# Six early adjacency conversions, and layer-2 products moved to later positions in five blocks

**Trace summary.** The page is one execution under the profiler, slowest core; times in us unless marked ns, Lnnn a source line. Parts: engine busy times, 40 slices in busy tenths (PEclk is TensorE's granted clock), DMA queues, the critical chain, the costliest instruction groups (busy, mean ns, idle before and its releaser), DMA issues.

```text
span 1304.4 us, 33507 instructions
## 1 busy us (share of the span) xinstructions
PE 1234.8 (95%) x14800; PEld 986.0 (76%) x14800; DVE 921.1 (71%) x1291; ACT 593.3 (45%) x536; POOL 63.1 (5%) x65
## 2 busy tenths in 40 slices
PE   4878979996999999999999999999999999999997
PEld 3878979995998898888888888888788654444443
DVE  6378898886879878977887788678766545564323
ACT  5777756655675576467357623762453010000000
POOL 3321100000000000000000000000000000000000
PEclk9999999998999999999999999999999999999999
DMA  9049999999999899789867966694664291973312
GB/s 324 17 170 420 420 418 414 419 418 421 350 405 418 346 364 420 300 294 422 357 259 282 420 259 257 255 419 181 233 231 182 69 367 57 332 281 137 140 54 67
DMA packets 91365, 378.24 MB, mean 290 GB/s; under 512 B 8576, under 2 KB 25024, under 8 KB 58448
## 3 DMA queue, kind: packets, MB, share of 16 engines
q1 hardware_dynamic: 76368, 348.19, 67.7%
q0 software_dynamic: 6400, 23.66, 5.2%
q10 hardware_dynamic: 8448, 4.20, 1.1%
HBM read 326.17 MB, written 49.84 MB: 288 GB/s over the span
## 4 chain that ended last, share of the span: by engine, by line
PE 76%; DMA 14%; DVE 4%; ACT 4%; issue 1%; SPq 0%; ACTq 0%; DVEq 0%
PE fp_bank L1409 18%; PE fp_bank L1381 14%; DMA fp_adj<-in_adjG 14%; PE fp_bank L1361 14%; PE fp_bank L1359 13%; PE fp_bank L1363 13%; ACT fp_a L893 2%; PE fp_bank L1457 1%; DVE fp_seen L1114 1%; PE fp_bank L1399 1%; DVE fp_both L1094 1%; ACT fp_values L952 1%; DVE fp_stats L1218 1%; PE fp_bank L1448 1%; PE fp_bank L1435 1%
## 5 line engine op out<-in xcount | busy, mean ns | idle before, releaser
L1094 DVE SCALAR_TENSOR_TENSOR fp_both<-fp_rise,fp_ranks,fp_a 128x1024 f32<-128x1024 f32 x512 | 633.5, 1282 | 182.4 <-issue 128.0
L1359 PE MATMUL fp_bank<-fp_ef,fp_both 128*128 128x129 f16 x4096 | 719.7, 220 | 19.8 <-DVE fp_ef L1211 13.6
L1361 PE MATMUL fp_bank<-fp_ef,fp_both 128*128 128x129 f16 x4096 | 720.0, 224 | 0.0
L1363 PE MATMUL fp_bank<-fp_ef,fp_both 128*128 128x129 f16 x4096 | 719.4, 219 | 0.0
L893 ACT ACTIVATE fp_a<-fp_adj 128x2048 fp8e4<-128x2048 int32 x256 | 479.2, 1906 | 142.4 <-DMA fp_adj<-in_adjG 133.4
L1359 PEld LDWEIGHTS fp_bank<-fp_ef,fp_both 128*128 128x128 f16 x4096 | 398.8, 97 | 35.4 <-issue 22.3
L1361 PEld LDWEIGHTS fp_bank<-fp_ef,fp_both 128*128 128x128 f16 x4096 | 401.3, 98 | 13.4 <-issue 0.3
L1363 PEld LDWEIGHTS fp_bank<-fp_ef,fp_both 128*128 128x128 f16 x4096 | 410.0, 100 | 0.0
L1381 PE MATMUL fp_bank<-fp_a,fp_values 128*128 128x512 fp8e4 x896 | 213.3, 381 | 11.2 <-ACT fp_part L906 11.2
L1409 PE MATMUL fp_bank<-fp_adj,fp_values 128*128 128x512 fp8e4 x832 | 184.8, 381 | 0.0
L1409 PEld LDWEIGHTS fp_bank<-fp_adj,fp_values 128*128 128x128 f16 x832 | 81.7, 98 | 95.3 <-issue 1.7
(11 more groups left out here) (116 smaller groups left out, 397.8 us busy)
## 6 DMA issues: line engine op xcount, KB each, us to landing
fp_adj<-in_adjG SPq DMA_DIRECT2D x256, 1024.0 KB, 14.5
a_scratch<-fp_a SPq DMA_DIRECT2D x144, 256.0 KB, 15.8
fp_adj<-a_scratch SPq DMA_DIRECT2D x52, 512.0 KB, 6.2
fp_both<-a_scratch SPq DMA_DIRECT2D x20, 512.0 KB, 6.5
fp_values<-in_x SPq DMA_DIRECT2D x8, 512.0 KB, 7.2
fp_xin<-in_x POOLq DMA_DIRECT2D x8, 512.0 KB, 6.0
x_scratch<-fp_xin POOLq DMA_DIRECT2D x8, 512.0 KB, 6.7
fp_ef<-x_scratch POOLq DMA_DIRECT2D x2, 2048.0 KB, 17.7
```

Of the source, the lines that this page charges most:

```text
L1094: nc.vector.scalar_tensor_tensor(out=both[:, n % MASKS, jj, :, :].rearrange("p w k -> p (w k)").bitcast(F32), in0=rise[:, i % 2, :], scala ...
L1359: nc.tensor.matmul(acc(i, t), hi, ef[:, j, 0, :], start=fresh, stop=False, skip_group_check=True)
L1361: nc.tensor.matmul(acc(i, t), hi, ef[:, j, 1, :], start=False, stop=False, skip_group_check=True)
L1363: last = nc.tensor.matmul(acc(i, t), lo, ef[:, j, 0, :], start=False, stop=False, skip_group_check=True)
```

**Timings so far.**

| what | value |
|---|---|
| time, median of three runs | 1305.19 us (1305.14 to 1305.35) |
| the profiled execution's own time | 1306.03 us |
| its span in the trace | 1304.4 us |
| busy: TensorE, VectorE, ScalarE | 1234.8, 921.1, 593.3 us |
| conversion of one unit, ScalarE | 1906 ns, 256 times |
| first attention product | starts at 76.58 us |
| transfers, 100 to 300 us | busy all the time, 412 to 421 GB/s |
| TensorE's waits after 340 us | 0.6 us, for VectorE's masks |

**Computes.**

```python
h = relu(layernorm(x))
e = leaky_relu(h @ a[:128] + (h @ a[128:]).T, 0.01)
x = x + softmax(where(adj > 0, e, -9e15), axis=1) @ h          # layer 1
h = relu(layernorm(x))
x = x + (adj == 1) @ (h @ w1) + (adj == 2) @ (h @ w2) + (adj == 3) @ (h @ w3) + bias   # layer 2
```

**Change tried.** The direct units of blocks 2 to 6 are spread over the last 24 positions of the block rather than over all 32. Six units rather than two are converted before the exponentials, one at the end of each of the last six steps of the prologue's loop; the one-element exponential that brings its table in is issued right behind the last square root; and the conversion is written with `saturate=False`.

```diff
--- before.py
+++ after.py
@@ -49,6 +49,7 @@
 NU = NB * UB
 RAW = 6
 KEPT = 12
+EARLY = 6
 MASKS = 3
 PART = 3
 LOW = -3.0e38
@@ -70,6 +71,8 @@
     old = TB // 2 * i
     if i == 1:
         at = [19, 23, 27, 31]
+    elif i < NB - 1:
+        at = [UB - 1 - (old - 1 - k) * 24 // old for k in range(old)]
     else:
         at = [UB - 1 - (old - 1 - k) * UB // old for k in range(old)]
     early, late = iter(range(old)), iter(range(old, UB))
@@ -891,7 +894,7 @@
                             act.wait_ge(a8_out[old % KEPT], 16 * STORED_TO[old])
                     act.sem_inc(act_step, 1)
                     nc.scalar.activation(a8[:, n % KEPT, :], raw[:, n % RAW, :], ACT.Copy, scale=MARK,
-                                         saturate=True).then_inc(kept, 1)
+                                         saturate=False).then_inc(kept, 1)
 
                 def partial(i):
 
@@ -946,6 +949,8 @@
                     if c < NLC:
                         act.wait_ge(biased0, c + 1)
                         nc.scalar.activation(std0[:, span(c)], var0[:, span(c)], ACT.Sqrt).then_inc(rooted0, 1)
+                    if c == NLC - 1:
+                        nc.scalar.activation(warm[:, :], std0[:, 0:1], ACT.Exp, scale=0.0).then_inc(warmed, 1)
                     if 1 <= c <= NLC:
                         act.wait_ge(shifted0, c)
                         for t in range((c - 1) * LC, c * LC):
@@ -957,9 +962,8 @@
                             if k >= 2:
                                 act.wait_ge(scored, k - 1)
                             nc.scalar.activation(hT[:, k % 2, :], bank[:, k % 2, :], ACT.Copy).then_inc(hT_ready0, 1)
-                nc.scalar.activation(warm[:, :], std0[:, 0:1], ACT.Exp, scale=0.0).then_inc(warmed, 1)
-                convert(0)
-                convert(1)
+                    if c >= NLC + 2 - EARLY:
+                        convert(c - (NLC + 2 - EARLY))
                 act.wait_ge(bounded, 2)
                 nc.scalar.activation(src[:, :], off[:, :], ACT.Exp).then_inc(exped, 1)
                 nc.scalar.activation(grown[:, 1, :], off[:, :], ACT.Exp, scale=SLOPE - 1.0).then_inc(exped, 1)
@@ -970,7 +974,7 @@
 
                 for n in range(NU):
                     i, pos, p = UNITS[n]
-                    if n >= 2:
+                    if n >= EARLY:
                         convert(n)
                     if i == 0 and n % 4 == 3 and n // 4 + 1 < NLC:
                         weigh_values(n // 4 + 1)
```

**Estimate beforehand.** The adjacency transfers were taken to bound the kernel at first, TensorE from about 304 us on. The terms summed as 1305.2 - 11 + 12 + 2 = about 1308 us; predicted 1307.5 us, range 1298 to 1313.

**Effect.** Change in run time: +0.36%.

The changed kernel takes 1310.71 us (median of six runs, 1310.33 to 1311.24) against 1305.72 us for the kernel before, run beside it: a ratio of 1.0036, 95% interval 1.0024 to 1.0047. It is slower by 5 us, or 0.4%; each of its runs took longer than the longest of the kernel before (1307.14 us). The profiled execution's span is 1309.0 us, against 1304.4 us.

What follows compares the result with a forecast made beforehand.

Steps and rivals of the forecast that it cites:

- The stall that goes: Block 2: TensorE's 11.2 us wait for block 1's partial sum goes, so position 10 is reached some 11 us earlier.
- block 2's start to be paced by the transfers: In blocks 0, 1 and the start of block 2, each unit waits for its adjacency load; TensorE follows through positions 3 to 9.
- The price at the block starts: Blocks 3 to 6: masks of positions 3 and 5 come 1.5 and 1.7 us late, 13 us in all, 0.6 paid before.
- The prologue: Before block 0: four more conversions of 1.9 us and the earlier table load make scores 4 us later, exponentials 2 us later.
- the early conversions start no transfer sooner: Prologue: the seventh load still waits for the row copy, so converting units early brings no transfer forward.

**Why the prediction was right, and where its terms were off.**

The forecast was a slower kernel, 1307.5 us with 1298 to 1313; measured were 1310.71 us. The main cause of the slowdown: with no layer-2 product before position 8, nothing covers VectorE's row work at a block's start, so TensorE waits 3.2 us for masks at the start of each of blocks 2 to 6. With the late order (layer-2 products in the last 24 positions of a block) in blocks 3 to 6 alone the kernel took 1318.91 us, 13.6 us more than before. This outweighs the 10 us that block 2 gains from the stall that the change takes away, and the prologue costs 2.6 us more.

- **The stall that goes.** In block 2 of the kernel before TensorE stood still while ScalarE's copy of block 1's partial sum was outstanding. Forecast: TensorE reaches position 10 of block 2 some 11 us earlier. Block 2 took 108.5 us instead of 118.5, a gain of 10 us. The stall was 11.2 us, and TensorE's clock fell in it: the stretch from 296 to 306 us had a granted clock of 0.62 on average, a mean of the 1.2 and the 2.4 GHz level, and the first layer-2 product after the stall took 3.57 us where later ones take 1.73. The block's own waits for masks, 3.2 us, take part of that back. The forecast did not charge block 2 with them, since it held block 2's start to be paced by the transfers; in the changed kernel VectorE idled 2.0 us for TensorE at the end of block 1, so TensorE was already the slower one there.
- **The price at the block starts.** Forecast: 13 us in blocks 3 to 6, of which 0.6 was paid before, from two waits of 1.5 and 1.7 us. Measured: 1.77 and 1.47 us in block 3, and 2.6 + 3.6 + 3.6 + 3.6 = 13.3 us over the four blocks. The mechanism was tried by putting two layer-2 products of each of blocks 3 to 6 back to positions 2 and 5: blocks 4 to 6 then gave back 2.6 us each, and the waits there fell from 3.2 us to 0.6 or 0.7. Block 3 gave nothing back, because its product at position 2 then waited 5.8 us for the previous block's partial sum.
- **The prologue.** Forecast: scores 4 us later, exponentials and everything behind them 2 us later. In the changed kernel's trace they were 3.45 and 1.6 us later; on average over the three profiles with six early conversions and the four with the old prologue, 3.9 and 2.1 us. With the prologue's part alone the kernel took 1307.88 us, 2.6 us more than before. With two early conversions rather than six it took 1304.73 us, no measurable difference from before. So the four added conversions are what the prologue's part costs. That the early conversions start no transfer sooner held: in the changed kernel the row copy came at 82.7 us, 1.6 us later than before, and from 76 to 86 us the transfers moved 23 GB/s, against 69 before, so the loads resumed behind it and not earlier.
- **The terms that were off.** The sum was forecast as -11 + 12 + 2 = +3 us; it came out as -10 + 13.3 + 2.9 = +6.2 us by the blocks of the two profiles (6.3 before rounding), and +5.0 us in the medians. All three terms were off to the same side by about 1 us. Block 2's own waits for masks were left out. Blocks 4 to 6 lost 3.6 us each where the waits alone are 3.2; what the other 0.4 us are was not traced. Block 1 ended 2.9 us later, not 2, but profiles with the same prologue differ by 0.7 to 0.8 us there, and their averages by 2.5. Behind block 6 the changed kernel's profile got 1.7 us back, because the clock fell there in the profile of before and not in its own; whether that belongs to the change is open.
- **What the forecast did not see.** It took the stall's worth as block 2's own matter. It is not: with the late order in block 2 alone the kernel took 1302.48 us, 2.8 us less than before, since the same wait came back in block 3 with 6.0 us; ScalarE's copy of the partial sum was still paced by the transfers there. In the whole change block 3 is late as well, so the forecast's gain of 11 us nearly held, but for a reason that it had not worked out; that part was luck. With blocks 2 and 3 late the kernel took 1297.68 us, 7.9 us less than before. So the late order earns its price in blocks 2 and 3. In blocks 4 to 6 it only costs: with the old order there no wait for a partial sum was left in that run.

The parts add up only with that in mind: block 2 alone (-2.8), blocks 3 to 6 alone (+13.6) and the prologue alone (+2.6) make +13.4 us, while the whole is +5.0; of the 8.4 us between, 7.8 are what block 3 lost to the returned stall with block 2 alone (120.65 us instead of 112.82), which block 3's late order keeps away in the whole.

**What to carry to other kernels.**

Work that an engine does early in a stage may be what covers another engine's work at the stage's start; before moving it later, count the buffers between the two and what the second engine must do in that time. A wait that hangs on a stage paced by transfers may not be removed by moving one consumer: follow the same wait into the next blocks, and move consumers as far as the transfers lag, and no further. Work put ahead of its need is free only in an engine's idle time that nobody waits behind: here four conversions of 1.9 us, 7.6 us in all, delayed the scores by 2.5 to 3.4 us.

**What the runs showed of the hardware.**

TensorE's clock after one and the same pause fell in some profiles and not in others. Early in the last stage, where the stored units are multiplied behind block 7, TensorE waits some 2.7 us for VectorE, in the profiles of all eight kernels. (With a second wait there it makes 3.1 us, so TensorE's waits after 340 us in the kernel before are 3.7 us in all, not the 0.6 us of the table.) In the four whose block 2 has the old order (before, blocks 3 to 6 late, the prologue's part with six and with two conversions) the granted clock then fell, to 0.83 on average over a stretch of 10 us, and the time from block 6 to the span's end was 410.9 to 411.4 us; in the four whose block 2 is late it stayed at 1.00, and that time was 409.4 to 409.5 us. There is one profile of each kernel, and executions of one kernel differ as well: with blocks 3 to 6 late, two had a span of 1317.9 and 1318.4 us at a mean granted clock of 0.987 and 0.988, two of 1316.6 and 1316.4 us at 0.991. So the order in block 2 is not shown to decide it; what does stays open.

The conversion to 8 bits with saturation brought table loads with it: in the kernel before, a load of 1.28 us stands ahead of the first conversion behind an exponential, at 60.91 and again at 70.85 us. Without saturation the conversions run behind the exponential with no load, at 51.40, 57.23 and 62.72 us, and the next load comes only with a square root in block 1, at 203.67 us. In the kernel with two early conversions the third one stands where it stood before, behind the exponentials, and starts at 69.81 us with no load; and in the kernel before, plain copies without the flag run behind the exponentials with no load, at 67.74 and 70.23 us. So the traces point to the flag, though no run changed it alone.

The Trainium skill, on the page "ScalarE: Activation LUTs", section "Table sets: the hidden batching unit", says that cheap functions such as copy are in every set. The trace agrees for the conversions without saturation and not for those with it. The same page, in "What ACT_TABLE_LOAD costs", gives about 1283 ns for a load and about 1380 ns for a drain with it. The load's 1283 ns is what the profile shows; of the drain nothing is to be seen where the load follows a copy in the kernel before: the copy ends at 59.38, the load starts at 59.39, and the exponential starts at 60.69 us.
